# Splitting the thirteen gathered tiles of a chunk 4, 3, 3, 3 over its four groups of samples, with the pieces of each engine's slots in another order

## The chip, the core and the metric

The kernel runs on one core of one Trainium2 chip. The metric is the device time of one execution in microseconds; the profile shows one execution, engine by engine.

## What is computed

For each of 512 samples, 26 rows of 64 numbers are gathered from 26 embedding tables. Each row is projected to 128 channels and normalised, the 26 rows are mixed into 32, each of the 128 channels is normalised over those 32, and the 32 vectors and a projection `x` of the dense features are multiplied pairwise. The 528 products go through a linear layer and a normalisation, and then, beside the dense features, through three layers of a perceptron.

```python
x = layer_norm(dense_t @ Wd.T, gd, bd)
y = layer_norm(jnp.einsum('bnd,ed->bne', sparse_t, Ws), gs, bs)
y = jnp.einsum('bne,pn->bep', y, Wsi)
y = layer_norm(y, gsi, bsi)
y = jnp.swapaxes(y, 1, 2)
T = jnp.concatenate([x[:, None, :], y], axis=1)
Z = jnp.einsum('bnd,bmd->bnm', T, T)
Zflat = Z[:, TRIL_I, TRIL_J]
out = layer_norm(Zflat @ Wl.T, gl, bl)
...
h = jnp.maximum(h @ W_top1 + b_top1, 0.0)
h = jnp.maximum(h @ W_top2 + b_top2, 0.0)
y = h @ W_top3
```

## The kernel before, in words

The 512 samples are eight chunks of 64. A chunk is 64 x 26 = 1664 rows, which are thirteen tiles of 128 rows; tile t of a chunk holds rows 128t to 128t + 127. GpSimd (POOL) gathers the tiles in order, one indirect DMA for each (L307). One tile, the last of chunk 4, is fetched row by row from SyncE's queue instead.

A chunk is worked on as four groups of 16 samples. Group w needs 3.25 tiles, beginning at tile 3.25w. `GROUP` says which tiles are prepared in which of the four steps: tiles 0 to 3, 4 to 7, 8 to 9 and 10 to 12. There are 32 such steps m = 4 x chunk + group. One step goes through these stations:

- `turn_rows(m)` on TensorE (L857) waits for the group's gathers (`gath`) and for `qe_done` of the step before, and transposes its tiles two at a time into `etp`. The pairs come from `pairs(w)`. A group of an odd number of tiles ends in a pair that takes one tile a second time. So four tiles are two transposes, two tiles are one, and three tiles are two.
- `copy_turned(m)` on ScalarE (L657) copies the whole of `etp` to `et`.
- `by_gram(m)` on TensorE (L868) waits for that copy (`et_c`) and multiplies each pair by the Gram matrix. The pair that repeats a tile multiplies 64 columns where the others multiply 128. Each product is two instructions.
- `rows_by_gram`, `variance`, `invert_rows` and `scale_rows` on VectorE (L417, L423, L429, L435) and `std_of_rows` on ScalarE (L662) make the scaled rows `es`.
- `mix_rows(m)` on TensorE (L886) mixes 26 rows to 32, `copy_u(m)` on ScalarE (L667) copies, and `to_channels(m)` on TensorE (L900) projects onto channels, on top of what `seed(m)` (ScalarE, L632) wrote.
- `square_channels` (L673) and `std_of_channels` (L677) on ScalarE, `squares_of_channels` (L441), `invert_channels` (L446) and `scale_channels` (L451) on VectorE normalise the channels into `T`.
- `products(m)` on TensorE (L926) waits for `T` (`t_ok`) and multiplies pairwise, and `copy_products(m)` on ScalarE (L685) copies the result to `zs`.

Eight steps make a block of 128 samples, on which the upper layers run: `turn_first` and `turn_second` (VectorE, L463, L471), `turn_tiles` (L938), `turn_five` (L947), `out_products` (three parts, L957), `out_five` (L961), `turn_out` (L1008), `first_layer` (L1019), `second_layer` (L1047), `third_layer` (L1056).

The engines run a software pipeline of slots n = 0 to 37. In slot n TensorE does `to_channels(n - 3)`, `mix_rows(n - 2)`, `turn_rows(n)`, `products(n - 4)` and `by_gram(n)`, with pieces of the upper layers at distances given by `block_at(n, d)`, which is true once in eight slots: distance d falls in the slots with n mod 8 = (d + 3) mod 8. Extra pieces run early: `turn_x`, `sums_of_x`, `hidden_dense` (L1084) and `shift_weights` (L1101, slots 4 to 8). Within a slot each engine's order is written out by hand as a list of `if` statements, and every engine executes its list strictly in order. `keep_clock` is a number of dummy matmuls near the end.

In the text T(n), G(n), P, V and M stand for `turn_rows`, `by_gram`, `products`, `to_channels` and `mix_rows` of slot n.

Of the kernel before, what the change touches and what calls it, by code (L numbers as in the profile page):

```python
# [48 lines left out]

GROUP = [(0, 4), (4, 8), (8, 10), (10, 13)]  # L50

# [39 lines left out]
def tower(nc, tables, ids, lone_ids, consts, hot, wst, wsi_rows, gs, bs, pair_shifts, wlt,  # L91
          dense_t, wdt, gd, bd, gl, bl, w1, b1, w2, b2, w3, out):
    ctx = ExitStack()
    with ctx:  # L94
# [218 lines left out]
        def _(dve):  # L313
# [217 lines left out]
            build_mix(3)  # L531
            for n in range(SLOTS):
                k = block_at(n, 3)
# [5 lines left out]
                k = block_at(n, 9, LAST - 1)  # L539
                if k is not None:  # L540
                    add_dense(k)
                if 0 <= n - WLM_SLOT < NQ:
                    low_weights(n - WLM_SLOT)
                if n == N + 3:
                    scale_out(LAST - 1)
                if n == N + 2:
                    moments_of_out(LAST - 1)
                k = block_at(n, 7, LAST - 1)
                if k is not None:
                    scale_out(k)  # L550
                if n == N - 1:
                    low_features(LAST - 1)
                if 0 <= n - 1 < N:
                    rows_by_gram(n - 1)
                if 0 <= n - 4 < N:
                    invert_channels(n - 4)
                if n == 0:
                    pair_coefficients(0)
                if 0 <= n - 1 < N:
                    variance(n - 1)  # L560
                if 0 <= n - 4 < N:
                    scale_channels(n - 4)
                if 0 <= n - 1 < N:
                    invert_rows(n - 1)
                if n == 1:
                    pair_coefficients(1)
# [5 lines left out]
                k = block_at(n, 1)  # L572
                if k is not None:
                    turn_first(k, 0)
# [4 lines left out]
                k = block_at(n, 1)  # L579
                if k is not None:  # L580
                    turn_first(k, 1)
            dve.wait_ge(z_t, LAST)
# [19 lines left out]
        def _(act):  # L602
# [137 lines left out]
            for n in range(SLOTS):  # L740
                if 0 <= n - 4 < N:
                    std_of_channels(n - 4)
                k = block_at(n, 9, LAST - 1)
                if k is not None:
                    relu_first(k)
                if 0 <= n - WLM_SLOT < NQ:
# [5 lines left out]
                if n == 0:  # L752
# [4 lines left out]
                if 0 <= n - 3 < N:  # L757
                    square_channels(n - 3)
# [3 lines left out]
                if 0 <= n - 1 < N:  # L762
                    std_of_rows(n - 1)
                if n == N + 2:
                    std_of_out(LAST - 1)
                if 0 <= n - 2 < N:
                    copy_u(n - 2)
                if n < N:
                    copy_turned(n)
                if n % NW == NW - 1 and n < N:  # L770
                    put_x(n // NW)
                if 0 <= n - 2 < N:
                    seed(n - 2)
                k = block_at(n, 3)
# [5 lines left out]
                if n == 1:  # L780
                    copy_sums()
                k = block_at(n, 7, LAST - 1)
                if k is not None:
                    affine(k, 0)
                for i in range(1, len(HD) // 2):
                    if n == HD[2 * i + 1]:
                        copy_hidden(i)
# [6 lines left out]
                k = block_at(n, 9, LAST - 1)  # L794
                if k is not None:
                    relu_second(k)
                k = block_at(n, 7, LAST - 1)
                if k is not None:
                    affine(k, 1)
                k = block_at(n, 7, LAST - 1)  # L800
                if k is not None:
                    affine(k, 2)

# [20 lines left out]
        def _(pe):  # L824
# [283 lines left out]
            for n in range(SLOTS):  # L1108
                if 0 <= n - W5_SLOT < NT:
                    shift_weights(n - W5_SLOT)  # L1110
                if 0 <= n - 3 < N:
                    to_channels(n - 3)
                if 0 <= n - 2 < N:
                    mix_rows(n - 2)
                if n == N + 1:
                    out_five(LAST - 1).then_inc(o_done, 1)
                if n == 0:
                    turn_x()
# [4 lines left out]
                if n < N:  # L1123
                    turn_rows(n)
                k = block_at(n, 7, LAST - 1)
                if k is not None:
                    turn_out(k)
                k = block_at(n, 5, LAST - 1)
                if k is not None:
                    out_products(k, 2)  # L1130
                k = block_at(n, 9, LAST - 1)
                if k is not None:
                    second_layer(k, 0)
                k = block_at(n, 3)
                if k is not None:
                    turn_tiles(k, 0)
                if n == N + 3:
                    keep_clock(1)
                k = block_at(n, 9, LAST - 1)
                if k is not None:  # L1140
                    second_layer(k, 1).then_inc(m2_done, 1)
                if n == 1:
                    sums_of_x()
                if n == N - 1:
                    out_products(LAST - 1, 0)
                if n == N - 1:
                    out_products(LAST - 1, 1)
                if n == N + 0:
                    out_products(LAST - 1, 2)
# [4 lines left out]
                k = block_at(n, 4, LAST - 1)  # L1154
                if k is not None:
                    out_products(k, 0)
                k = block_at(n, 4, LAST - 1)
                if k is not None:
                    out_products(k, 1)
# [3 lines left out]
                k = block_at(n, 3)  # L1163
                if k is not None:
                    turn_tiles(k, 1)
# [3 lines left out]
                if n == N + 2:  # L1169
                    keep_clock(4)  # L1170
                if 0 <= n - 4 < N:
# [5 lines left out]
                    products(n - 4)  # L1177
                if n < N:
# [4 lines left out]
                for at, slot in enumerate(HD):  # L1183
                    if n == slot:
                        hidden_dense(at)

# [88 lines left out]
```

## Time and profile before

| | us |
|---|---|
| median of 3 runs | 168.81 (168.36 to 170.68) |
| the profiled execution, its own time | 168.31 |
| span of that execution in the trace | 166.5 |
| TensorE matmul busy | 152.7 (92%) |
| VectorE busy | 112.4 (68%) |
| ScalarE busy | 100.1 (60%) |
| GpSimd busy | 98.3 (59%) |

The span runs from the first to the last instruction of the trace; the execution's own time has 1.8 us more around it. "Busy" of TensorE is that of matmuls whose ends are modelled, so a text that needs what one group of them costs takes the distance from its start to the start of the group after it.

### The profile page before, as it was taken

What the parts mean: (1) busy time and instruction counts of PE and PEld (TensorE: products, weight loads), DVE (VectorE), ACT (ScalarE), POOL (GpSimd) and SP (SyncE); (2) the same over time, 40 slices, a digit from 0 to 9 for tenths busy, and PEclk for the clock granted to TensorE, in tenths of its full rate; (3) what the DMA queues carried; (4) which work ended last, traced back from release to release, by engine and by line L of the source; (5) the groups of instructions that cost most, each with busy time, mean ns of one, the idle gap of its engine ahead of it and who ended that gap; (6) DMA issues with size and microseconds to landing.
All of it is one profiled execution on the core that took longest, in us unless ns stands there. A gap on an engine that the chain in (4) does not pass through costs nothing.

```text
span 166.5 us, 5662 instructions
## 1 busy us (share of the span) xinstructions
PE 152.7 (92%) x2155; PEld 118.0 (71%) x2155; DVE 112.4 (68%) x319; ACT 100.1 (60%) x292; POOL 98.3 (59%) x107
## 2 busy tenths in 40 slices
PE   7398798898888997999999999999999899989994
PEld 6184454565567776877789888767998777779883
DVE  3627562657878979956975898569488766985520
ACT  3201335677878786765796689558767766653221
POOL 3777777777777777777777777777777600000000
PEclk9956999999999999999999999999999999999999
DMA  5831137111742111111111111111111100000000
GB/s 126 290 98 26 26 68 308 25 32 33 203 167 31 29 24 37 29 24 34 25 28 29 34 28 24 31 28 28 32 28 24 35 0 4 2 6 4 0 0 0
DMA packets 6609, 8.32 MB, mean 50 GB/s; under 512 B 3395, under 2 KB 4293, under 8 KB 6454
## 3 DMA queue, kind: packets, MB, share of 16 engines
q0 software_dynamic: 3296, 3.38, 10.3%
q1 hardware_dynamic: 2998, 4.41, 8.4%
q8 instruction: 17, 0.28, 0.7%
q10 hardware_dynamic: 288, 0.17, 0.4%
q14 instruction: 10, 0.08, 0.1%
HBM read 7.95 MB, written 0.00 MB: 48 GB/s over the span
## 4 chain that ended last, share of the span: by engine, by line
POOL 56%; issue 18%; PE 17%; DMA 3%; DVE 1%; ACT 1%; POOLq 1%
POOL emb L307 56%; DMA emb<-in_tables,idx 2%; PE ps L957 2%; PE ps L1019 2%; PE ps L1029 2%; PE ps L979 2%; PE ps L886 1%; PE ps L900 1%; PE ps L1039 1%; DMA ids_sb<-in_ids 1%; PE ps L1047 1%; PE ps L926 1%; PE ps L1008 1%; POOLq L94 1%; PE ps L1056 1%
## 5 line engine op out<-in xcount | busy, mean ns | idle before, releaser
L307 POOL DMA_INDIRECT emb<-in_tables,idx x103 | 98.1, 952 | 33.7 <-issue 31.1
L673 ACT ACTIVATE vsq<-ps 128x512 f32<-128x512 f32 x32 | 19.2, 599 | 14.3 <-PE ps L900 13.9
L886 PE MATMUL ps<-mix,es 128*64 128x64 f32 (+5 forms) x320 | 25.3, 280 | 0.0
L886 PEld LDWEIGHTS ps<-mix,es 128*64 128x64 f32 x320 | 19.9, 136 | 5.3 <-DVE es L435 0.8
L868 PE MATMUL ps<-gram,et 128*128 128x128 f32 (+1 forms) x112 | 20.6, 300 | 3.1 <-ACT et L657 2.7
L900 PE MATMUL ps<-u,wg 64*128 64x128 f32 x256 | 22.9, 297 | 0.2
L900 PEld LDWEIGHTS ps<-u,wg 64*128 64x128 f32 x256 | 16.8, 186 | 7.5 <-issue 5.0
L451 DVE TENSOR_TENSOR T<-ps,r 128x512 f32<-128x512 f32 x32 | 21.8, 680 | 0.1
L441 DVE TENSOR_REDUCE ss<-vsq 128x16 f32<-128x512 f32 x32 | 21.1, 659 | 0.0
L632 ACT ACTIVATE ps<-shift 128x512 f32<-128x512 f32 x32 | 19.2, 600 | 0.0
L868 PEld LDWEIGHTS ps<-gram,et 128*128 128x128 f32 x112 | 14.9, 190 | 5.5 <-ACT et L657 4.5
L926 PEld LDWEIGHTS ps<-T 128*32 128x32 f32 x1024 | 12.2, 110 | 9.3 <-issue 8.7
L417 DVE TENSOR_TENSOR qe<-ps,emb 128x256 f32<-128x256 f32 (+2 forms) x32 | 11.7, 366 | 10.5 <-PE ps L868 10.4
L685 ACT ACTIVATE zs<-ps 128x136 f32<-128x136 f32 x32 | 9.1, 283 | 13.9 <-PE ps L926 13.8
L926 PE MATMUL ps<-T 128*32 128x34 f32 x1024 | 15.2, 198 | 2.2 <-issue 2.2
L857 PE MATMUL ps<-const_sb,emb 128*128 128x128 f32 x56 | 12.9, 300 | 0.8 <-DMA emb<-in_tables,idx 0.5
L657 ACT ACTIVATE et<-ps 128x256 f32<-128x256 f32 x32 | 12.2, 381 | 2.4 <-PE ps L857 2.4
L667 ACT ACTIVATE u<-ps 128x256 f32<-128x256 f32 x32 | 12.0, 376 | 0.1
L435 DVE TENSOR_TENSOR es<-emb,rstd 128x256 f32<-128x256 f32 (+2 forms) x32 | 11.5, 361 | 0.0
L429 DVE RECIPROCAL rstd<-std 128x4 f32<-128x4 f32 (+2 forms) x32 | 5.4, 169 | 7.7 <-ACT std L662 6.8
L423 DVE TENSOR_REDUCE var<-qe 128x4 f32<-128x256 f32 (+2 forms) x32 | 10.5, 329 | 0.1
L662 ACT ACTIVATE std<-var,eps 128x4 f32<-128x4 f32 (+2 forms) x32 | 9.3, 291 | 1.2 <-DVE var L423 1.1
(137 smaller groups left out, 220.0 us busy)
## 6 DMA issues: line engine op xcount, KB each, us to landing
emb<-in_tables SPq DMA_DIRECT2D x128, 0.2 KB
emb<-in_tables,idx POOLq DMA_INDIRECT x103, 2.4
wl_sb<-in_wlt SPq DMA_DIRECT2D x1, 1280.0 KB, 6.4
w_sb<-in_w SPq DMA_DIRECT2D x2, 512.0 KB, 4.8
w_sb<-in_w SPq DMA_DIRECT2D x1, 768.0 KB
dn<-in_dense_t SPq DMA_DIRECT2D x1, 512.0 KB, 3.8
wsi_sb<-in_wsi_rows SPq DMA_DIRECT2D x1, 208.0 KB, 3.3
hot_sb<-in_hot SPq DMA_DIRECT2D x1, 160.0 KB
```

The lines of the kernel that those rows point to most:

```text
L307: nc.gpsimd.indirect_dma_start(emb[:, c, t, :], None, tables, bass.IndirectOffsetOnAxis(ap=idx[:, at:at + 1], axis=0),).then_inc(gath[c][w ...
L441: nc.vector.tensor_reduce(ss[:, m % 2, :], vsq[:, m % 2, :].rearrange("p (s q) -> p s q", s=WIN), AX.X, ALU.add).then_inc(ss_ok, 1)
L451: nc.vector.tensor_tensor(T[:, c % 2, WIN * w:WIN * (w + 1), 2:C].rearrange("p (h s) q -> p h s q", h=2), vp[m % 2].rearrange("p h (s q) - ...
L632: nc.scalar.activation(vp[m % 2].rearrange("p h (s q) -> p h s q", s=HALF), shift[:, :].unsqueeze(1).unsqueeze(1).broadcast_to([P, 2, HALF ...
L657: nc.scalar.activation(et[:, m % 2, :, :], etp, ACT.Copy).then_inc(et_c, 1)
L667: nc.scalar.activation(u[:, m % 2, :], up, ACT.Copy).then_inc(u_copied, 1)
L673: nc.scalar.activation(vsq[:, m % 2, :].rearrange("p (h c) -> p h c", h=2), vp[m % 2], ACT.Square).then_inc(sq_ok, 1)
L857: last = nc.tensor.transpose(etp[:, i, :], emb[:, c, t:t + 2, :].rearrange("p t d -> p (t d)"), ident)
L868: last = nc.tensor.matmul(qp[:, at:at + 2 - lone, :], et[:, m % 2, i, :], gram[:, D * lone:], start=True, stop=True)
L886: last = nc.tensor.matmul(up[D * h:D * h + D, PROJ * s0:PROJ * (s0 + ns)], es[:, c % 2, t, :], mix[:, t, at:at + ns, :].rearrange("p b q - ...
L900: last = nc.tensor.matmul(vp[m % 2][:, h, at:at + HP // 2], wg[rows, :], u[rows, m % 2, at:at + HP // 2], start=False, stop=(at > 0), skip ...
L926: last = nc.tensor.matmul(gp[32 * j:32 * j + 32, C * g:C * (g + 1)], T[:, c % 2, s, 2:C], T[:, c % 2, s, :], start=True, stop=True)
```

## The change

The second group loses tile 7 and the third gains it. Groups 1, 2 and 3 of a chunk have now three tiles each, so two transposes and two products each (one of them of 64 columns). A chunk has eight pairs where it had seven.

```diff
-GROUP = [(0, 4), (4, 8), (8, 10), (10, 13)]
+GROUP = [(0, 4), (4, 7), (7, 10), (10, 13)]
```

The lists of all three compute engines are put in another order; nothing is added to them or taken from them. TensorE's list in a slot, before and after (pieces that exist in few slots in brackets):

- before: [shift_weights] V M [turn_x] [first_layer 0, 1] T [turn_out] [out_products 2] [second_layer] [turn_tiles 0] [keep_clock 1] [sums_of_x] [first_layer 2, 3] [out_products 0, 1] [out_five] [turn_tiles 1] [keep_clock 4] [turn_five] [third_layer] P G [keep_clock 1, turn_out of the last but one] [hidden_dense]
- after: [sums_of_x] V M [out_products 2] T [out_products 0] [turn_tiles 0, a slot earlier] [keep_clock 1, a slot earlier] [second_layer 0] [turn_out] [first_layer 0, 1] [out_products 1] [turn_tiles 1] [first_layer 2, 3] [second_layer 1] [out_five] [keep_clock 4] [turn_x] [shift_weights] G [turn_five] [third_layer] P [hidden_dense] [keep_clock 1, turn_out of the last but one]

The lines of TensorE's list that matter most:

```diff
             for n in range(SLOTS):
-                if 0 <= n - W5_SLOT < NT:
-                    shift_weights(n - W5_SLOT)
+                if n == 1:
+                    sums_of_x()
                 if 0 <= n - 3 < N:
                     to_channels(n - 3)
                 if 0 <= n - 2 < N:
                     mix_rows(n - 2)
+                k = block_at(n, 5, LAST - 1)
+                if k is not None:
+                    out_products(k, 2)
...
+                if n < N:
+                    turn_rows(n)
+                k = block_at(n, 4, LAST - 1)
+                if k is not None:
+                    out_products(k, 0)
+                k = block_at(n, 2)
+                if k is not None:
+                    turn_tiles(k, 0)
+                if n == N + 2:
+                    keep_clock(1)
...
                 if n == 0:
                     turn_x()
...
+                if 0 <= n - W5_SLOT < NT:
+                    shift_weights(n - W5_SLOT)
                 if n == N + 5:
                     first_layer(LAST - 1, 0)
                     first_layer(LAST - 1, 1)
-                if n == N + 2:
-                    keep_clock(4)
+                if n < N:
+                    by_gram(n)
...
                     products(n - 4)
-                if n < N:
-                    by_gram(n)
```

ScalarE: `copy_turned(n)` comes before `copy_u(n - 2)`, and in slot 0 before `affine_x`; `square_channels` comes before `wlm_hi`; `copy_hidden` goes to the end of the slot.

```diff
-                if n == 0:
-                    affine_x()
...
+                if n < N:
+                    copy_turned(n)
+                if 0 <= n - 2 < N:
+                    copy_u(n - 2)
...
+                if n == 0:
+                    affine_x()
```

VectorE: `variance(n - 1)` comes ahead of `invert_channels(n - 4)`; `low_weights` behind `scale_channels`; both parts of `turn_first` ahead of `invert_rows(n - 1)`; `pair_coefficients(1)` in slot 1 ahead of `rows_by_gram(0)`.

```diff
+                if n == 1:
+                    pair_coefficients(1)
...
+                if 0 <= n - 1 < N:
+                    rows_by_gram(n - 1)
+                if 0 <= n - 1 < N:
+                    variance(n - 1)
...
+                k = block_at(n, 1)
+                if k is not None:
+                    turn_first(k, 0)
+                k = block_at(n, 1)
+                if k is not None:
+                    turn_first(k, 1)
                 if 0 <= n - 1 < N:
                     invert_rows(n - 1)
```

## Rows read from the trace of the kernel before

**Rows 1.** The page: busy time of the engines, share, instructions.
```profile
PE 152.7 (92%) x2155; PEld 118.0 (71%) x2155; DVE 112.4 (68%) x319; ACT 100.1 (60%) x292; POOL 98.3 (59%) x107
```

**Rows 2.** TensorE's waits: line, releaser, us in total, times, longest.
```profile
PE ps L857 <- DMA emb<-in_tables,idx: 0.5, 1, 0.5
```

**Rows 3.** The gathers alone: duration min/median/max in ns, first and last start.
```profile
L307 POOL DMA_INDIRECT emb<-in_tables,idx x103: 940/944/1164, 3.0 to 131.2; - x103
...
DMA to landing us min/median/max: 2.3/2.4/3.9
```

**Rows 4.** Timeline of TensorE, slot 25 and the head of slot 26: start, length.
```profile
111.75 0.44 PE L857 MATMUL ps<-const_sb,emb 128*128 128x128 f32 x2
112.12 0.46 PE L926 MATMUL ps<-T 128*32 128x34 f32 x32
112.66 0.71 PE L868 MATMUL ps<-gram,et 128*128 128x128 f32 x4
113.31 0.71 PE L900 MATMUL ps<-u,wg 64*128 64x128 f32 x8
...
114.66 0.33 PE L857 MATMUL ps<-const_sb,emb 128*128 128x128 f32 x1
...
115.72 0.49 PE L868 MATMUL ps<-gram,et 128*128 128x128 f32 x2
116.15 0.72 PE L900 MATMUL ps<-u,wg 64*128 64x128 f32 x8
```

**Rows 5.** Timeline of slot 3, in which no products exist yet, TensorE and ScalarE.
```profile
29.82 0.44 PE L857 MATMUL ps<-const_sb,emb 128*128 128x128 f32 x2
...
30.29 0.38 ACT L657 ACTIVATE et<-ps 128x256 f32<-128x256 f32 x1
...
30.73 0.66 PE L868 MATMUL ps<-gram,et 128*128 128x128 f32 x4 [0.47 <-ACT et L657]
```

**Rows 6.** Timeline of TensorE in slot 27, a group of three tiles.
```profile
120.64 0.46 PE L926 MATMUL ps<-T 128*32 128x34 f32 x32
121.03 0.66 PE L868 MATMUL ps<-gram,et 128*128 128x128 f32 x4
121.62 0.60 PE L900 MATMUL ps<-u,wg 64*128 64x128 f32 x6
```

**Rows 7.** Timeline of TensorE at slots 0, 5, 9, 13.
```profile
18.67 0.71 PE L868 MATMUL ps<-gram,et 128*128 128x128 f32 x4 [0.98 <-ACT et L657]
...
38.22 0.46 PE L926 MATMUL ps<-T 128*32 128x34 f32 x32 [0.43 <-issue]
...
52.39 0.44 PE L857 MATMUL ps<-const_sb,emb 128*128 128x128 f32 x2
...
64.80 0.41 PE L857 MATMUL ps<-const_sb,emb 128*128 128x128 f32 x2 [0.29 <-DVE qe L417]
```

**Rows 8.** Timeline of ScalarE in slot 0, and of VectorE in slot 1.
```profile
17.57 0.78 ACT L648 ACTIVATE xt<-ps,vec 128x512 f32<-128x512 f32 x1 [0.61 <-PE ps L1072]
...
22.04 0.18 DVE L429 RECIPROCAL rstd<-std 128x4 f32<-128x4 f32 x1 [1.75 <-ACT std L662]
```

**Rows 9.** Timeline of TensorE: the transposes of slots 17 and 23.
```profile
80.51 0.44 PE L857 MATMUL ps<-const_sb,emb 128*128 128x128 f32 x2
...
102.63 0.44 PE L857 MATMUL ps<-const_sb,emb 128*128 128x128 f32 x2
```

**Rows 10.** Timeline of TensorE: slot 30 and the transposes of slot 31.
```profile
131.27 0.33 PE L857 MATMUL ps<-const_sb,emb 128*128 128x128 f32 x1 [0.53 <-DMA emb<-in_tables,idx]
131.43 0.64 PE L938 MATMUL ps<-const_sb,ZT 128*128 128x128 f32 x4
132.00 0.46 PE L947 MATMUL ps<-const_sb,ZT 128*32 128x128 f32 x8
132.24 0.49 PE L926 MATMUL ps<-T 128*32 128x34 f32 x32
...
134.48 0.44 PE L857 MATMUL ps<-const_sb,emb 128*128 128x128 f32 x2
```

More of the change, by code:

```diff
@@ L745, in _ @@
                     relu_first(k)
+                if 0 <= n - 3 < N:
+                    square_channels(n - 3)
                 if 0 <= n - WLM_SLOT < NQ:
@@ L756, in _ @@
                     std_of_out(k)
-                if 0 <= n - 3 < N:
-                    square_channels(n - 3)
+                if 0 <= n - 1 < N:
+                    std_of_rows(n - 1)
+                if n < N:
+                    copy_turned(n)
+                if 0 <= n - 2 < N:
+                    copy_u(n - 2)
                 if n == W5_SLOT + NT:
@@ L761, in _ @@
                     nc.scalar.activation(wl5[:, :], fp, ACT.Copy).then_inc(a_w5, 1)
[L762 to L767, printed above, removed]
-                if n < N:
-                    copy_turned(n)
                 if n % NW == NW - 1 and n < N:
                     put_x(n // NW)
+                if n == 0:
+                    affine_x()
                 if 0 <= n - 2 < N:
                     seed(n - 2)
+                k = block_at(n, 7, LAST - 1)
+                if k is not None:
+                    affine(k, 0)
+                k = block_at(n, 7, LAST - 1)
+                if k is not None:
+                    affine(k, 1)
                 k = block_at(n, 3)
@@ L779, in _ @@
                     affine(LAST - 1, 1)
-                if n == 1:
-                    copy_sums()
+                k = block_at(n, 9, LAST - 1)
+                if k is not None:
+                    relu_second(k)
+                if n == N + 2:
+                    std_of_out(LAST - 1)
                 k = block_at(n, 7, LAST - 1)
                 if k is not None:
[L784 to L787, printed above, removed]
+                    affine(k, 2)
                 if 0 <= n - 4 < N:
@@ L793, in _ @@
                         copy_y(block_at(n, THIRD_AT, LAST - 1))
[L794 to L802, printed above, removed]
+                for i in range(1, len(HD) // 2):
+                    if n == HD[2 * i + 1]:
+                        copy_hidden(i)
             act.wait_ge(t_ok, N)
@@ L1114, in _ @@
                     mix_rows(n - 2)
+                k = block_at(n, 5, LAST - 1)
+                if k is not None:
+                    out_products(k, 2)
                 if n == N + 1:
                     out_five(LAST - 1).then_inc(o_done, 1)
-                if n == 0:
-                    turn_x()
+                if n < N:
+                    turn_rows(n)
+                k = block_at(n, 4, LAST - 1)
+                if k is not None:
+                    out_products(k, 0)
+                k = block_at(n, 2)
+                if k is not None:
+                    turn_tiles(k, 0)
+                if n == N + 2:
+                    keep_clock(1)
+                k = block_at(n, 9, LAST - 1)
+                if k is not None:
+                    second_layer(k, 0)
+                k = block_at(n, 7, LAST - 1)
+                if k is not None:
+                    turn_out(k)
                 k = block_at(n, 8, LAST - 1)
@@ L1122, in _ @@
                     first_layer(k, 1)
-                if n < N:
-                    turn_rows(n)
-                k = block_at(n, 7, LAST - 1)
+                if n == N - 1:
+                    out_products(LAST - 1, 0)
+                k = block_at(n, 4, LAST - 1)
                 if k is not None:
[L1127 to L1133, printed above, removed]
+                    out_products(k, 1)
                 k = block_at(n, 3)
                 if k is not None:
[L1136 to L1149, printed above, removed]
+                    turn_tiles(k, 1)
                 k = block_at(n, 8, LAST - 1)
@@ L1153, in _ @@
                     first_layer(k, 3).then_inc(m1_done, 1)
-                k = block_at(n, 4, LAST - 1)
+                k = block_at(n, 9, LAST - 1)
                 if k is not None:
[L1156 to L1159, printed above, removed]
+                    second_layer(k, 1).then_inc(m2_done, 1)
                 k = block_at(n, 5, LAST - 1)
@@ L1162, in _ @@
                     out_five(k).then_inc(o_done, 1)
-                k = block_at(n, 3)
-                if k is not None:
-                    turn_tiles(k, 1)
+                if n == N + 2:
+                    keep_clock(4)
+                if n == N + 0:
+                    out_products(LAST - 1, 2)
+                if n == 0:
+                    turn_x()
+                if 0 <= n - W5_SLOT < NT:
+                    shift_weights(n - W5_SLOT)
                 if n == N + 5:
@@ L1177, in _ @@
                     products(n - 4)
-                if n < N:
-                    by_gram(n)
+                for at, slot in enumerate(HD):
+                    if n == slot:
+                        hidden_dense(at)
                 if n == N + 2:
```

50 lines of the change are left out of this document (18 added, 32 removed).

## The prediction

> **What bounds the kernel now.** I read the page first: matmuls are busy for 92% of the span and no other engine for more than 68% [rows 1]. The chain that ended last, however, runs through the gathers for 56% of the span, so there are two candidates, and the next view has to choose. In TensorE's waits only one transpose ever waited for a gather, 0.5 us, in slot 30 [rows 2, 10]. The gathers are 103 in number from 3.0 to 131.2 us, one every 1.25 us, and land 2.3 to 3.9 us after issue [rows 3]. So tile 12 of the last chunk, issued at 131.2, can't be used before about 133.5, and T(31) starts at 134.48 [rows 10]. The two streams end within 1 us of each other. TensorE sets the time, and right behind it stands a floor: whatever T(31) gains, it gains at most 1.0 us, since the gathers wait for no engine.
>
> Where TensorE's time goes I read from starts in the timeline, as matmul ends are modelled. A slot without upper-layer work is the clearest [rows 4]: T at 111.75, P 112.12, G 112.66, V 113.31, and the next T at 114.66. That is 0.37 + 0.54 + 0.65 + 1.35 (V and M) = 2.91 us. P alone takes 0.39 (120.64 to 121.03 in [rows 6]), so 0.15 us of the 0.54 is G's wait for `et`. What matters is the distance T to G: the transposes must finish, ScalarE must copy, and only then can G start. Slot 3, where no products exist, shows this distance bare: transposes at 29.82, copy at 30.29, G at 30.73, so 0.91 us [rows 5], of which the transposes themselves occupy 0.2. Anything that stands between T and G in the list is free up to 0.7 us. That is the fact on which the prediction turns.
>
> **The change, part by part.** I follow T(n) from slot to slot. Before, T(3) is at 29.82, T(9) at 52.39, T(13) at 64.80, T(17) at 80.51, T(23) at 102.63, T(31) at 134.48 [rows 5, 7, 9, 10]. Slot times given without a group are differences of such starts in the same view.
>
> *The eighth pair.* Per chunk, group 1 goes from four tiles to three: its G from 0.64 to 0.59 us (113.31 - 112.66 against 121.62 - 121.03) [rows 4, 6]. Group 2 goes from two tiles to three: G from 0.43 (116.15 - 115.72) to 0.59 [rows 4, 6], and one transpose more, 0.04 us by the distance to the next group (0.16 for one, 0.20 for two, where other work follows). The columns multiplied stay 832 a chunk. Net 0.15 us a chunk, 1.2 us in all; it is contained in the slot times below, not added. ScalarE and VectorE handle the same number of elements in the same number of instructions, so nothing there. These rows show the pair inside a stream, which is where it will stand.
>
> The Trainium skill (TensorE: Matmul & The Clock Gate, Back-to-back issue gap) puts the sustained spacing of 128-column matmuls at about 81 ns; the eight instructions of V take 0.64 us, 80 ns each, so the trace agrees there. By the page's figure the pair (three instructions) would be an estimated 0.24 us, 1.9 us in all, and the total 0.7 us higher than mine.
>
> *G ahead of P.* In the new list nothing stands between T and G in a slot without other work, so G starts 0.91 us after T and P no longer fills that time. Slots 17 and 25 become 0.91 + 0.59 + 0.39 + 1.35 = 3.25 instead of 2.91: +0.35. Slots 18 and 26 have `turn_out` between T and G, 0.5 us: T(26) to G was 1.06 with P inside [rows 4], and becomes the 0.91 wait with P behind; with the second pair +0.4. Slots 21 and 29 get the first `turn_tiles` from the slot after, two transposes, 0.27 us (half of the 0.57 in [rows 10]), too little to fill 0.7: +0.5. Slots 22 and 30 lose it and keep the second `turn_tiles`; `turn_five` (0.24) and P stand behind G: 0.91 + 0.59 + 0.24 + 0.42 + 1.40 = 3.56 instead of 3.20: +0.35. In the slots with `first_layer`, `second_layer` and `out_products` between T and G (23, 19, 20, 15) and with `out_five` (16, 24) the cover is longer than 0.7 us, and they come out even; pieces that move past a T only move time between two neighbours. So six slots 17 to 22 cost +1.6. Slots 25 to 30 cost the same less the 0.6 us that slot 30's transpose lost to its late gather, which a later T no longer meets: +1.0. Slots 13 to 16: the two waits in slot 13 (T 0.29 us for `qe` [rows 7], P 0.6) are covered, and slot 14 pays: together +0.2.
>
> *Slots 9 to 12* are all bare. They took 12.41 us (2.8 to 3.3 each) and become 4 x 3.25 = 13.0; both parts of `turn_first` (1.8 us of VectorE) now stand ahead of `scale_rows` in slot 12, so `mix_rows` of slot 13 waits for them, about 0.3: together +0.9 to +1.0.
>
> *Where the new list gains.* In slots 4 to 8 `shift_weights` (0.95 us) moves from the head of the slot into the space between T and G, and P, which waited for `T` there (0.43 us idle in slot 5 [rows 7]), comes behind G. Slots 3 to 8 took 22.57 us. Now: 2.8 for slot 3, which loses `shift_weights` to behind T(4); slot 4 is 0.2 + 0.95 + 0.55 + 0.39 + 1.37 = 3.45; in slots 5 to 8 ScalarE does `wlm_hi` (0.72) between `square_channels` and `copy_turned`, which puts G 1.4 after T instead of 1.15, so 3.7 each. Sum 21.05: -1.5. In slot 0, G waited 1.37 us after T (18.67 against 17.30), since ScalarE did `affine_x`, 0.78 us, before the copy [rows 7, 8]; now the copy comes first and `turn_x` stands in the gap. In slot 1 `sums_of_x` leaves the gap, which opens by 0.7; slot 2 pays the pair. Together -0.35. I take VectorE's `pair_coefficients(1)`, some 1.7 us now ahead of `rows_by_gram(0)`, at nothing: VectorE idled 1.75 us waiting for `std` in slot 1 [rows 8], and `hidden_dense` (1.7) and `sums_of_x` (1.2) stand between G(0) and T(1). Without that cover it costs up to 1.2 us. SyncE's queue gets its two releases (`et_t` 1 and 6) a little earlier; the weights that hang on them are first needed many slots later.
>
> *The end.* Behind T(31) the list is the same but for one dummy matmul group that moves from ahead of the last P to ahead of the P before. `T` for the last P is ready at about that moment, so nothing is gained; the P before is 0.27 later, and ScalarE's `std_of_channels` behind its copy: +0.1.
>
> **Sum**: -0.35 - 1.5 + 1.0 + 0.2 + 1.6 + 1.0 + 0.1 = +2.0 us (slots 23 and 24 even). T(31) moves from 134.5 to 136.4. The profiled execution's 168.31 becomes 170.3; it was 0.5 under the median of the runs, so the median goes from 168.81 to 170.8 (+1.2%). A change under 2%, 3.4 us here, is about what this kernel's measurement can't tell from none.
>
> The terms that the trace doesn't show: slot times of an order that never ran. The wait T to G is bounded by 0.7 idle us in each bare slot (slot 3's, which I took) and by the 0.15 that a plain slot idles now; with the second value in all ten slots the penalty of 17 to 22, 25 to 30 and 9 to 12 drops from 3.6 to the pair alone, 0.9. I take the first, as slot 3 is the only row of the new order. The gain of slots 0 to 8 is bounded by nothing and by 2.5 (P's and G's waits all gone).
>
> **Rivals.** (1) *The floor.* TensorE keeps pace after all, the early gain is whole, and T(31) starts as soon as the last gather has landed: 133.5 to 134.2. For it: T(31) starts 3.3 us after its last gather's issue, against 2.4 for the median landing [rows 3, 10], so TensorE isn't far from the gathers, and with three tiles in group 1 the gathers of that group are ready 1.25 us earlier. Against: T(31) would have to run without the gaps of slot 3. Time: 168.81 - 0.6 = 168.2, at the least 167.8. The Trainium skill (Perfetto Trace Analysis, Identifying the Most-Contended Engine) holds that matmul occupancy is no measure of headroom and that weight loads are; those stand at 71% here, and by that rule the idle gaps would vanish in slack, which is this rival. (2) *The early gain fails.* VectorE or ScalarE holds the slots 0 to 8 at their present length: `wlm_hi` ahead of `copy_turned`, or `pair_coefficients(1)` ahead of the first `qe`, delays every G behind it. Its point: it decides if `copy_turned` in slots 5 to 8 starts over 0.9 us after T, where `shift_weights` no longer covers it. Then the 1.85 is lost and the later penalty stands: +3.9, 172.7, slower by over 2%. For it: ScalarE's list is a strict order, and `copy_turned` follows the square, `wlm_hi` and `std_of_rows` there. Against: ScalarE is busy 60% of the span only [rows 1], and in slot 0 to 3 it mostly waited. (3) *The reordering does not do what the list says*, since waits for `t_ok` now stand behind G and V's seed is late: V in a bare slot needs `seed`, which now follows two copies, done 1.7 us after T, against V at 1.9. If it slips by 0.2 in ten slots: +4, the same time as (2).
>
> **How the numbers follow.** The forecast, +0.9 to +3.4: 0.56. The floor, with everything up to +0.9: 0.24, within 2% as well save 0.03 for a gain in the tail on top. Rivals 2 and 3: 0.20 together, of which 0.18 beyond 2%. Faster 0.03, same 0.79, slower 0.18. The range goes from the floor's 167.8 to rival 2's 172.7.
>
> **What the profile after should show.** T to G of 0.9 us in slots 9 to 12, 17 and 25, with the wait put on `et`; G on three tiles 0.59; slots 4 to 8 at 3.4 to 3.8 us; T(9) near 50.5, T(13) 64, T(23) 102.7, T(31) 136.4; no transposes waiting for a gather; 32 us from T(31) to the end. Wrong if T(31) is at 134.5 or less, if T(9) isn't ahead of 52.4, or if VectorE shows up as releaser of M or V over many slots.

## The result and the profile after

The new kernel takes 169.13 us (median of 20 runs) against 168.06 for the kernel before (20 runs, same chip): ratio 1.0061, 95% interval 1.004 to 1.0081. It is slower by 1.0 us; the forecast was slower by 2.0. (By the yardstick of 2% that the prediction uses the two kernels count as equal, and the interval still excludes 1.) The profiled execution has a span of 167.7 us against 166.5, so +1.2. The 168.81 that stood ahead of the prediction came from three runs and was 0.7 above the median of twenty.

Busy times on the page of the new kernel, to set beside [rows 1]. 24 matmul instructions were added, and the busy share of matmuls fell: TensorE stands idle more often. (About 0.6 of the 1.3 us by which its busy time fell is due to the granted clock at the start and not to the change, see "Smaller terms" below: the run of the exchange alone, with the same list up to there and the full clock, is busy for 14.7 of the first 21 us, and the kernel before for 15.3.)
```profile
PE 151.4 (90%) x2179; PEld 120.2 (72%) x2179; DVE 118.8 (71%) x319; ACT 100.1 (60%) x292; POOL 98.7 (59%) x107
```

TensorE's waits (line, releaser, us in total, times, longest). The wait of `by_gram` (L868) for ScalarE's copy stands at the top with fifteen cases; waits for gathers are two, where [rows 2] had one of 0.5.
```profile
PE ps L868 <- ACT et L657: 5.8, 15, 0.6
...
PE ps L857 <- DMA emb<-in_tables,idx: 0.8, 2, 0.5
PE ps L900 <- ACT ps L632: 0.7, 2, 0.4
```
The first of these rows in the kernel before:
```profile
PE ps L868 <- ACT et L657: 2.7, 5, 1.0
```

Slot 17 in TensorE's timeline, to set beside the bare slot 25 of [rows 4]. From the transposes to `by_gram` it is 0.91 us with nothing between, as slot 3 had shown [rows 5]; the slot takes 3.24 us where it took 2.91.
```profile
80.12 0.44 PE L857 MATMUL ps<-const_sb,emb 128*128 128x128 f32 x2
81.03 0.66 PE L868 MATMUL ps<-gram,et 128*128 128x128 f32 x4 [0.47 <-ACT et L657]
81.62 0.46 PE L926 MATMUL ps<-T 128*32 128x34 f32 x32
82.01 0.72 PE L900 MATMUL ps<-u,wg 64*128 64x128 f32 x8
...
83.36 0.44 PE L857 MATMUL ps<-const_sb,emb 128*128 128x128 f32 x2
```

Starts of the transposes of slots 9, 13 and 31, to set beside [rows 7, 10]: 2.4 us ahead at T(9), 0.8 ahead at T(13), 1.3 behind at T(31).
```profile
50.02 0.44 PE L857 MATMUL ps<-const_sb,emb 128*128 128x128 f32 x2
...
63.96 0.44 PE L857 MATMUL ps<-const_sb,emb 128*128 128x128 f32 x2
...
135.81 0.44 PE L857 MATMUL ps<-const_sb,emb 128*128 128x128 f32 x2
```

T(n) all along, in us. The columns are the length of each stretch before, its change in the profile, what was forecast, and the change between the two kernels when neither ever waits for a gather (the runs with gathers spared, below).

| stretch | before | change | forecast | gathers spared |
|---|---|---|---|---|
| start to T(9) | 52.39 | -2.4 | -1.85 | see below |
| T(9) to T(13) | 12.41 | +1.5 | +1.0 | +1.5 |
| T(13) to T(17) | 15.71 | +0.45 | +0.2 | -0.15 |
| T(17) to T(23) | 22.12 | +1.15 | +1.6 | +1.15 |
| T(23) to T(25) | 9.12 | -0.35 | 0 | -0.35 |
| T(25) to T(31) | 22.73 | +0.95 | +1.0 | +1.15 |
| T(31) to the end | 32.0 | -0.1 | +0.1 | -0.15 |
| sum | 166.5 | +1.2 | +2.05 | |

### The profile page after: what moved, and what is told of

It reads as the page before. It is cut to its first block, busy times and chain, and to the rows that moved or that the text cites. A ratio compares the mean times of both kernels' runs of the same rounds, so it can differ in the third digit from the quotient of the medians.

```text
span 167.7 us, 5710 instructions
## 1 busy us (share of the span) xinstructions
PE 151.4 (90%) x2179; PEld 120.2 (72%) x2179; DVE 118.8 (71%) x319; ACT 100.1 (60%) x292; POOL 98.7 (59%) x107
## 4 chain that ended last, share of the span: by engine, by line
POOL 53%; PE 22%; issue 18%; DMA 3%; DVE 1%; ACT 1%; POOLq 1%
POOL emb L307 53%; DMA emb<-in_tables,idx 2%; PE ps L886 2%; PE ps L1047 2%; PE ps L900 2%; PE ps L957 2%; PE ps L1019 2%; PE ps L1029 2%; PE ps L979 2%; PE ps L926 2%; PE ps L868 1%; PE ps L1039 1%; DMA ids_sb<-in_ids 1%; PE ps L1056 1%; PE ps L857 1%
## 5 line engine op out<-in xcount | busy, mean ns | idle before, releaser
L868 PEld LDWEIGHTS ps<-gram,et 128*128 128x128 f32 x128 | 17.2, 190 | 14.1 <-ACT et L657 13.7
L868 PE MATMUL ps<-gram,et 128*128 128x128 f32 (+1 forms) x128 | 20.3, 281 | 6.1 <-ACT et L657 5.8
L900 PE MATMUL ps<-u,wg 64*128 64x128 f32 x256 | 22.9, 297 | 0.7 <-ACT ps L632 0.7
L632 ACT ACTIVATE ps<-shift 128x512 f32<-128x512 f32 x32 | 19.5, 608 | 0.0
L900 PEld LDWEIGHTS ps<-u,wg 64*128 64x128 f32 x256 | 16.9, 186 | 3.0 <-issue 1.7
L417 DVE TENSOR_TENSOR qe<-ps,emb 128x192 f32<-128x192 f32 (+1 forms) x32 | 11.7, 366 | 5.4 <-PE ps L868 5.1
L857 PE MATMUL ps<-const_sb,emb 128*128 128x128 f32 x64 | 13.8, 297 | 1.1 <-DMA emb<-in_tables,idx 0.8
L446 DVE RECIPROCAL r<-sd 128x16 f32<-128x16 f32 x32 | 8.0, 249 | 7.0 <-ACT sd L677 6.6
L423 DVE TENSOR_REDUCE var<-qe 128x3 f32<-128x192 f32 (+1 forms) x32 | 11.8, 370 | 1.1
L435 DVE TENSOR_TENSOR es<-emb,rstd 128x192 f32<-128x192 f32 (+1 forms) x32 | 11.7, 365 | 0.1
L677 ACT ACTIVATE sd<-ss,eps 128x16 f32<-128x16 f32 x32 | 9.6, 302 | 0.3 <-DVE ss L441 0.3
```

The source lines that it names most:

```text
L632: nc.scalar.activation(vp[m % 2].rearrange("p h (s q) -> p h s q", s=HALF), shift[:, :].unsqueeze(1).unsqueeze(1).broadcast_to([P, 2, HALF ...
L857: last = nc.tensor.transpose(etp[:, i, :], emb[:, c, t:t + 2, :].rearrange("p t d -> p (t d)"), ident)
L868: last = nc.tensor.matmul(qp[:, at:at + 2 - lone, :], et[:, m % 2, i, :], gram[:, D * lone:], start=True, stop=True)
L900: last = nc.tensor.matmul(vp[m % 2][:, h, at:at + HP // 2], wg[rows, :], u[rows, m % 2, at:at + HP // 2], start=False, stop=(at > 0), skip ...
```

## Experiments

Each ratio is to the kernel before, in runs on the same chip. T, G, P, V and M are named as before.

**Regrouping alone.** The kernel before with its own order and only this line changed:
```diff
-GROUP = [(0, 4), (4, 8), (8, 10), (10, 13)]
+GROUP = [(0, 4), (4, 7), (7, 10), (10, 13)]
```


> The kernel before with the tiles grouped 4, 3, 3, 3 and its own order. The pair alone: by_gram of group 2 grows from 0.43 to 0.59, that of group 1 falls from 0.64 to 0.59, one transpose more; T(31) 0.9 to 1.2 us later less what slot 30 loses of its wait for a gather (0.5): total 0.4 to 1.2 us over the kernel before. Theory C' (the pair is hidden in slack, as TensorE isn't the bound): no change, within 0.2 us.

Measured: 169.53 us, ratio 1.0067 (1.0039 to 1.0094), so +1.1 us. The eighth pair costs about what the prediction gave it (1.2). In the profile of this run no transpose waited for a gather; T(1) to T(31) grew by 0.7 us although the late gather of the kernel before, which had cost slot 29 some 0.65 us, is gone, so TensorE's slots give the pair 1.3 us. The ratio also means that the new order, on top of the new grouping, costs nothing measurable: 1.0061 against 1.0067. The prediction gave the order +0.8.

**New order, old grouping.**
```diff
-GROUP = [(0, 4), (4, 7), (7, 10), (10, 13)]
+GROUP = [(0, 4), (4, 8), (8, 10), (10, 13)]
```


> The new kernel's order with the tiles grouped 4, 4, 2, 3 as before. Theory A with the pair at 0.15 us a chunk: T(31) 0.8 to 1.2 us earlier than in the new kernel, total level with the kernel before (168.0 to 168.4). Theory B (the pair is the whole cost): the same sign, but slots 17 and 25 fall to 2.9. By a rival in which the earlier readiness of group 1 (tile 7 no longer needed) is worth something, waits for gathers grow in slots 13, 17, 25 and 29, and part of the gain is given back: 168.5 to 169.

Measured: ratio 1.0043 (1.0006 to 1.0079). That is 0.7 us over the kernel before, where the first expectation had it level; it fits the third, that longer waits for gathers give back part of the gain. In the new order the regrouping costs 0.2% where it cost 0.67% in the old, though the intervals overlap. How long the old grouping waits for gathers is read below, in another order.

**G behind P in every slot**, the rest as in the new kernel.
```diff
-                if n < N:
-                    by_gram(n)
...
                     products(n - 4)
+                if n < N:
+                    by_gram(n)
```


> The new kernel with by_gram put back behind products in every slot; all else as in the new kernel, eighth pair included. Theory A (the gap between the transposes and by_gram, filled by nothing in bare slots, is the main cost): slots 9 to 12, 17 and 25 fall from 3.25 to 3.7 us to about 2.9 to 3.0, slots 18, 21, 22 lose 0.2 to 0.4 each, and T(31) comes from 135.8 to near the floor of the last gather, 133.6 to 134.6; total 0.4 to 1.3 us under the kernel before. Theory B (the eighth pair is the cost, the order is neutral): slots stay where they are within 0.1, total 0.6% over the kernel before. Theory C (filled slots got shorter because by_gram is followed by products and not by to_channels): slot pairs 15+16, 19+20, 23+24 lengthen by 0.2 to 0.4 us each.

Measured: 169.1 us, ratio 1.0035 (1.0008 to 1.0061), an interval that overlaps that of the new kernel. In the slots Theory A's sign is right, its size isn't: slot 17 fell only from 3.24 to 3.13, slots 9 to 12 from 13.94 to 13.26, and T(31) is at 135.56 and not at 133.6 to 134.6. TensorE in slot 17 of this run:
```profile
80.10 0.44 PE L857 MATMUL ps<-const_sb,emb 128*128 128x128 f32 x2
80.76 0.46 PE L926 MATMUL ps<-T 128*32 128x34 f32 x32 [0.22 <-issue]
81.15 0.66 PE L868 MATMUL ps<-gram,et 128*128 128x128 f32 x4
81.87 0.71 PE L900 MATMUL ps<-u,wg 64*128 64x128 f32 x8
```
and ScalarE in the same slot:
```profile
80.58 0.38 ACT L657 ACTIVATE et<-ps 128x256 f32<-128x256 f32 x1
80.86 0.38 ACT L667 ACTIVATE u<-ps 128x256 f32<-128x256 f32 x1
81.12 0.61 ACT L632 ACTIVATE ps<-shift 128x512 f32<-128x512 f32 x1
```
Behind the gap stood a second one. P waits 0.22 for `T`, and V (L900) starts at 81.87, just after `seed` (L632) ends at 81.73, since ScalarE now does both copies ahead of it. Theory C held as well: with P ahead, the slot pairs 15+16 and 19+20 are 9.12 and 9.93 us instead of the new kernel's 8.77 and 9.53. So G ahead of P is worth 0.35 to 0.4 us in two filled slots.

**G behind P in bare slots only.**
```diff
+BARE = (9, 10, 11, 12, 13, 14, 17, 18, 21, 22, 25, 26, 29, 30)
...
-                if n < N:
+                if n < N and n not in BARE:
                     by_gram(n)
...
                     products(n - 4)
+                if n in BARE:
+                    by_gram(n)
```


> The new kernel with by_gram behind products only in the slots that have under 0.7 us of other work between transposes and by_gram: 9 to 14, 17, 18, 21, 22, 25, 26, 29, 30. Theory A: those slots shorten as in the run with all slots changed, and the filled ones keep the new kernel's shorter times, so T(31) would be 1 us or more earlier than there if the gathers allowed it; they don't, so the total is the floor's: 167.0 to 167.6 against 168.06 before. Theory B: 0.6% over the kernel before. If the floor is not real, the total goes below 166.8.

Measured: 168.64 us, ratio 1.0015 (0.9982 to 1.0047). TensorE's order got better, and waits for gathers took the gain, in four slots instead of two:
```profile
PE ps L858 <- DMA emb<-in_tables,idx: 2.0, 4, 0.9
```

**Five gathers spared**, in three orders and one variant. The floor was now the question. These kernels read tile 12 of five chunks as 128 neighbouring rows of the tables, with one plain DMA each, so those rows are not the ones that the ids name; everything downstream does its full work.
```diff
+SPARED = (1, 2, 3, 5, 6)
...
+            for c in SPARED:
+                sp.dma_start(emb[:, c, TILES - 1, :], tables[P * c:P * c + P, :]).then_inc(spared_in[c], 16)
...
-                    for t in range(t0, t1 - (w == NW - 1 and c in LONE)):
+                    for t in range(t0, t1 - (w == NW - 1 and c in LONE + SPARED)):
```
The kernel before:


> The kernel before with GpSimd spared five of its 103 gathers (tile 12 of chunks 1, 2, 3, 5 and 6 is read as 128 neighbouring rows of the tables by one plain DMA instead, so those rows are not the ones asked for; all engines' work on them stays). GpSimd's stream then ends 6 us earlier and no transpose should wait for it. Theory F (the gathers are a floor that takes part of every gain): the kernel before gains its 0.5 us wait in slot 30 and what its other executions lose to late landings, 0.5 to 1.0 us, and its runs spread less. Theory without a floor: no change, within 0.2 us.

The new kernel:


> The new kernel with the same five gathers spared. Theory F: it gains the 0.8 us of its two waits for gathers, 168.2 to 168.6, so that against the kernel before with the same sparing it is still 0.5 to 1.0 us slower: the difference of the two orders on TensorE alone. Rival (the loss of the new order is its gather waits, not its own slots): the two spared kernels are equal within 0.2 us.

G behind P in bare slots:


> The new order with by_gram behind products in bare slots, gathers spared as above. With the gathers in the way it had four waits, 2.0 us, and was level with the kernel before. Theory F: 1.5 to 2.0 us faster than with all gathers, 166.6 to 167.2, and faster than the spared kernel before. Without a floor: as with all gathers, 168.6.

The same, with ScalarE's order in the bare slots back as well:
```diff
+                if n in BARE:
+                    copy_u(n - 2)
                 if n < N:
                     copy_turned(n)
-                if 0 <= n - 2 < N:
+                if 0 <= n - 2 < N and n not in BARE:
                     copy_u(n - 2)
```


> As the last, and in the bare slots ScalarE does copy_u ahead of copy_turned as the kernel before does, so that seed, and with it to_channels, is 0.3 us earlier. Theory S (with products ahead of by_gram, what holds a bare slot at 3.1 to 3.2 us is to_channels waiting for seed): slots 10, 12, 17 and 25 fall to 2.9, twelve bare slots give 1 to 2.5 us together. Rival (products waiting for T from VectorE holds them): no change within 0.3 us.

Measured: 167.96, 168.97, 167.15 and 166.59 us; ratios to the unspared kernel before 0.9975 (0.9949 to 1.0001), 1.0025 (0.9995 to 1.0054), 0.9923 (0.9891 to 0.9955), 0.9901 (0.9869 to 0.9933). None of the four had a transpose that waited for a gather. Before and new still differ by 1.0 us (their two intervals just touch), so the loss of the new kernel isn't its gather waits but TensorE's own slots; the rival of the second run falls. Sparing gives 0.25% to the kernel before, 0.35% to the new one and 0.9% to the mixed order: the quicker the order, the more the gathers take. (In the profile of the spared kernel before, the first `shift_weights` waited 1.4 us, in all likelihood for its weights, as the view names no releaser, so the start up to T(9) isn't compared in the table above; by the medians the sum is +1.0.)

For the last step, slot 11 of the third run,
```profile
57.34 0.44 PE L865 MATMUL ps<-const_sb,emb 128*128 128x128 f32 x2
...
58.25 0.66 PE L876 MATMUL ps<-gram,et 128*128 128x128 f32 x4
59.32 0.71 PE L908 MATMUL ps<-u,wg 64*128 64x128 f32 x8 [0.41 <-ACT ps L637]
```
and of the fourth:
```profile
57.33 0.44 PE L867 MATMUL ps<-const_sb,emb 128*128 128x128 f32 x2
...
58.24 0.66 PE L878 MATMUL ps<-gram,et 128*128 128x128 f32 x4
59.03 0.72 PE L910 MATMUL ps<-u,wg 64*128 64x128 f32 x8
```
V's wait for `seed` (0.41) is gone. Slots 9 to 11 fell by 0.3 each, slot 12 rose by 0.3, and slot 17 stayed at 3.19. Theory S holds for three slots and not for the later ones. The medians differ by 0.6 us where 1 to 2.5 was expected, and the two intervals overlap.

**The same order with all gathers**, and with the old grouping.


> The new kernel, computing all of it, with by_gram behind products in the fourteen slots with little between transposes and by_gram, and in those ScalarE's copy_u ahead of copy_turned. With five gathers spared this order ran 166.6, 1% under the kernel before. Theory F (gathers are a floor at T(30) and T(31)): 167.4 to 168.2 with all gathers, faster than the kernel before by 0.2 to 0.5%, and three or more waits for gathers in the profile. Without a floor: 166.6.

> The order of the first run of this call with tiles grouped 4, 4, 2, 3. The pair's 1.1 us goes, but group 1 needs tile 7 again, whose gather is 1.25 us later. If the regrouping pays for itself once the order is quick enough to run into the gathers: equal within 0.2% to the same order with 4, 3, 3, 3, with longer waits for gathers. If the pair is a pure cost: 0.5% faster.

Measured: 168.36 us, ratio 0.9993 (0.996 to 1.0025), and 168.57 us, 0.9991 (0.9957 to 1.0026). An order that is 1% faster with spared gathers is level with the kernel before when it has to wait for them; the expected 0.2 to 0.5% did not show. TensorE's waits with the new grouping,
```profile
PE ps L860 <- DMA emb<-in_tables,idx: 1.3, 3, 0.5
```
and with the old one:
```profile
PE ps L860 <- DMA emb<-in_tables,idx: 2.7, 3, 1.4
```
With the new grouping a fourth wait belongs with the three:
```profile
80.30 0.44 PE L860 MATMUL ps<-const_sb,emb 128*128 128x128 f32 x2 [0.72 <-DVE T L452]
```
The view puts it down to VectorE, but `turn_rows` doesn't wait for `T`, and the gather issued at 76.7 took 3.6 us to land, so until 80.3. That makes 2.0 us against 2.7, so in these two profiles the regrouping saves 0.7 us of waiting against 1.1 to 1.3 us of work. The old grouping lost on the clock as well. After its longest wait (1.39 us, up to 63.83) TensorE worked without a break, and from 66 to 69 us it was granted 0.50 of its clock, the lower level of 1.2 GHz; V of slot 13 took 1.07 us instead of 0.65:
```profile
65.46 1.14 PE L903 MATMUL ps<-u,wg 64*128 64x128 f32 x8
66.53 1.33 PE L889 MATMUL ps<-mix,es 128*64 128x160 f32 x10
```
The ratios are equal: here the regrouping pays for its eighth pair and no more. How often the clock falls in this way was not measured. No kernel that computes everything came out measurably faster than the kernel before.

**`shift_weights` back at the head of the slot**, in the new kernel.
```diff
             for n in range(SLOTS):
+                if 0 <= n - W5_SLOT < NT:
+                    shift_weights(n - W5_SLOT)
...
-                if 0 <= n - W5_SLOT < NT:
-                    shift_weights(n - W5_SLOT)
```


> The new kernel with shift_weights back at the head of slots 4 to 8, as in the kernel before; nothing else. The prediction's step on the early slots: slots 3 to 8 grow from 20.7 to 22 or more, as the gap between transposes and by_gram opens by 0.7 in five slots: T(9) at 52 to 53.5 instead of 50.0; carried to the end it gives 1.5 to 3 us, less what the waits for gathers give back (0.8): 170.0 to 171.5. Rival (the gathers are behind TensorE there, so an early gain is lost later): T(31) and the total as in the new kernel, 169.1.

Measured: 173.49 us, ratio 1.0275 (1.0218 to 1.0332), against the new kernel's 1.0061: 3.6 us over it, above my range. (The medians differ by 4.4, but they come from two sets of runs in which the kernel before differed by 0.7.) T(9) is at 54.99 instead of 50.02, and slots 3 to 8 take 25.2 us, where the new kernel takes 20.7 and the kernel before 22.6. Slot 5 on TensorE:
```profile
37.94 0.44 PE L857 MATMUL ps<-const_sb,emb 128*128 128x128 f32 x2
39.07 0.66 PE L868 MATMUL ps<-gram,et 128*128 128x128 f32 x4 [0.70 <-ACT et L657]
...
40.05 1.12 PE L1101 MATMUL ps<-wl_sb,mm 128*128 128x512 f32 x2
41.11 0.72 PE L900 MATMUL ps<-u,wg 64*128 64x128 f32 x8
...
42.46 0.33 PE L857 MATMUL ps<-const_sb,emb 128*128 128x128 f32 x1
```
and in the new kernel:
```profile
36.05 0.44 PE L857 MATMUL ps<-const_sb,emb 128*128 128x128 f32 x2
36.33 1.02 PE L1101 MATMUL ps<-wl_sb,mm 128*128 128x512 f32 x2
37.19 0.66 PE L868 MATMUL ps<-gram,et 128*128 128x128 f32 x4
...
39.52 0.44 PE L857 MATMUL ps<-const_sb,emb 128*128 128x128 f32 x2
```
The 0.95 us piece fills the gap completely: 4.52 against 3.47 us. T to G is 1.13 without it, as `wlm_hi` delays the copy, and the piece itself takes 1.06 at the head and 0.86 in the gap. The other half of the lesson is in the 25.2: with `shift_weights` at the head, the rest of the new order makes these slots 2.6 us longer than in the kernel before. The gain that the prediction put at 1.5 is the difference of 4.5 us won and 2.6 lost, measured as 1.85.

**The exchange alone**: the kernel before, old grouping and old order, with G ahead of P in the eight filled slots.
```diff
+FILLED = (15, 16, 19, 20, 23, 24, 27, 28)
...
+                if n in FILLED:
+                    by_gram(n)
                 if 0 <= n - 4 < N:
                     products_copied(n - 4)
...
-                if n < N:
+                if n < N and n not in FILLED:
                     by_gram(n)
```


> The kernel before, 4, 4, 2, 3 and its own order, with by_gram ahead of products in the eight slots that have long pieces between transposes and by_gram (15, 16, 19, 20, 23, 24, 27, 28). Theory C (this exchange is what shortened the filled slots of the new kernel): each pair 15+16, 19+20, 23+24, 27+28 falls by 0.35 us, T(31) by up to 1.4, less the gathers' floor: 167.4 to 168.0. Rival (they got shorter because upper-layer pieces run undivided): the pairs stay as before within 0.1, total as before.

Measured: the pairs 15+16 and 19+20 fell from 9.12 and 8.53 us to 8.72 and 8.14, so Theory C, and the rival falls for most of it. (The other two pairs hold waits for gathers and aren't compared.) The total misses the expected 167.4 to 168.0 by its ratio, 0.9973 (0.9935 to 1.0011), which can't be told from the kernel before; there were three waits for gathers, 1.3 us, where that kernel had one of 0.5. Slot 20 of the kernel before,
```profile
92.03 1.95 PE L1047 MATMUL ps<-h,w_sb 128*128 128x128 f32 x16
93.91 0.46 PE L926 MATMUL ps<-T 128*32 128x34 f32 x32
94.30 0.71 PE L868 MATMUL ps<-gram,et 128*128 128x128 f32 x4
94.94 0.72 PE L900 MATMUL ps<-u,wg 64*128 64x128 f32 x8
```
and of this run:
```profile
91.50 1.95 PE L1048 MATMUL ps<-h,w_sb 128*128 128x128 f32 x16
93.28 0.61 PE L869 MATMUL ps<-gram,et 128*128 128x128 f32 x4
93.82 0.46 PE L927 MATMUL ps<-T 128*32 128x34 f32 x32
94.21 0.71 PE L901 MATMUL ps<-u,wg 64*128 64x128 f32 x8
```
From `second_layer` to V it is 2.91 us in the one and 2.71 in the other, with the same instructions and no wait in either. The 0.2 lies in two passages: `second_layer` to the next group 1.88 or 1.78, `by_gram` to the next 0.64 or 0.54.

## Why the prediction was wrong in size

**What held.** TensorE's own slots set the time; the gap from T to G is 0.91 us wherever nothing stands in it; the eight bare slots from 17 on (17, 18, 21, 22 and the same four of the next block) cost what was worked out for them (slot 17 +0.35, 18 +0.4, 21 +0.5, 22 +0.35; measured +0.33, +0.41, +0.48, +0.37, after taking `first_layer`'s move out of 18); the pair costs 1.1 us by the ratio and 1.3 in the slots, forecast 1.2. For the pair, the estimate of 1.9 us from the Trainium skill (TensorE: Matmul & The Clock Gate, Back-to-back issue gap) was too high, and the measurement decides. The early gain came, -2.4 against -1.85, and its mechanism was the one named, by the run that took it away; its size holds some luck, as told under the smaller terms.

**The step that failed** reads: "In the slots with `first_layer`, `second_layer` and `out_products` between T and G (23, 19, 20, 15) and with `out_five` (16, 24) ... they come out even". They don't. The four pairs 15+16, 19+20, 23+24 and 27+28 became 0.35 to 0.45 us shorter each, 1.6 us in all, the larger part of the order's cost in the bare slots of 17 to 30. I had priced each group by its distance to the next one in the old order and taken that distance to belong to the group. It belongs to the passage: 0.1 us less when G follows a long piece, 0.1 less when P and not V follows G. With 1.6 us taken off, 17 to 23 and 25 to 31 come to +1.15 each, and 13 to 17 to -0.15: the spared runs have these values.

**Smaller terms.** Slots 9 to 12 cost 1.5 and not 1.0: in slot 9 V waited 0.3 for `seed`, behind a copy (`wl5`) that I had not put in, and in slot 12 M waited 0.33 for `es`, which was forecast. The end gave 0.2 more. The early slots gave 0.5 more, and that is partly luck. Slots 3 to 8 took 20.7 us and not 21.05: 3.5 in slots 5 to 8 where 3.7 was forecast, since the copy let G start 1.14 after T and not 1.4, against 3.35 in slot 3 where 2.8 was, since V waited 0.41 there for `seed`. The rest lies ahead of T(1) and belongs to this pair of profiles. T(1) to T(9) is 29.4 to 29.5 us in all six profiles whose lists are the new kernel's up to there, 2.0 under the 31.45 of the kernel before, but T(1) itself lies anywhere from 20.59 (the new kernel's) to 21.98. The profile before, whose T(1) is at 20.94, had been granted 0.50 of the clock from 9 to 15 us, the lower level, after TensorE had idled for 2.47 us; the profile of the new kernel had the full clock there:
```profile
12.00:16.00 4.00, 4.00 (x12) 0.59 0.13 25
```
```profile
12.00:16.00 4.00, 3.30 (x15) 1.00 0.12 25
```
(stretch, its length, matmul busy time, granted clock, DMA share, GB/s; first before, then after.) In the kernel before this cost next to nothing: the run of the exchange alone, whose list is the same up to slot 14, had the full clock and T(9) at 52.31, 0.1 earlier. The new kernel with gathers spared had the lower clock, and T(9) at 50.46 instead of 50.02; but the clock alone doesn't place T(1), which was at 21.11 in a run with the full clock (`shift_weights` at the head).

**Gathers.** "No transposes waiting for a gather" failed. The new kernel had two such waits, in slots 15 and 28:
```profile
71.35 0.44 PE L857 MATMUL ps<-const_sb,emb 128*128 128x128 f32 x2 [0.51 <-DMA emb<-in_tables,idx]
...
124.28 0.44 PE L857 MATMUL ps<-const_sb,emb 128*128 128x128 f32 x2 [0.33 <-DMA emb<-in_tables,idx]
```
The single gather that was issued 3.6 us before the first of these:
```profile
L307 POOL DMA_INDIRECT emb<-in_tables,idx x1: 944/944/944, 67.8 to 67.8; - x1
...
DMA to landing us min/median/max: 3.6/3.6/3.6
```
It landed when T(15) began; the one behind T(28) was issued at 120.4 and took 3.8, and the one behind the wait of slot 30 in the kernel before took 3.7. All gathers of the new kernel together, set beside [rows 3]:
```profile
DMA to landing us min/median/max: 2.3/2.4/6.0
```
The one of 6.0 us was issued at 23.4, and nothing waited for it. My floor was drawn with the median for the last tile alone; it stands under every T that follows its last gather's issue by less than about 4 us. Together the waits make about 1.0 us more than forecast in this profile. The sum of the corrections, -1.6 + 0.5 - 0.5 - 0.2 + 1.0, is -0.8: from the forecast 2.05 to the 1.2 of the profile. Two misses cancel in part here, which is luck: the filled slots were priced 1.6 us too high, and waits for late gathers were put at nothing in the new kernel. Where no gather is waited for, that luck is gone: by the same steps the spared kernels would have differed by some 2.6 us (2.05 and the 0.6 of slot 30), and they differ by 1.0.

**The rivals.** The floor (1) is real, but it isn't what set this result, as the spared kernels differ by the same 1.0 us. The Trainium skill (Perfetto Trace Analysis, Identifying the Most-Contended Engine) has TensorE's headroom judged by the busy share of its weight loads, beside the share of its peak that it reaches. They are 72% busy here, so there is headroom; what the prediction drew from it for this rival, that the gaps would vanish in slack, did not happen, and the gaps in TensorE's list reach the end. Rival 2 did not happen: `wlm_hi` delayed the copy, but `shift_weights` covered the delay, and slot 1, with `pair_coefficients` in its new place, took 4.04 us where it had taken 4.47. Rival 3's place was right, V behind `seed`, with 0.7 us in all (0.41 in slot 3, 0.30 in slot 9).

## What to carry to other kernels

In a list that an engine executes strictly in order, ask of each pair of dependent instructions what stands between them: a piece that fills the round trip through another engine is worth its whole length, here up to 1 us in each of five slots, and the round trip has to be filled on every engine that it passes. Price a step that is moved by passages, from rows where the same two kinds follow each other, not by the mean of the step. And when a stream of gathers runs close behind, draw its floor under every step that uses them and with the late landings that the trace shows (here 3.6 to 3.8 us against a median of 2.4), and expect little of a better order until the stream is quicker: here 1% with five gathers spared, and nothing with all of them.

## What the runs showed of the hardware

- The same matmul groups in another succession take another time with no wait in between: `second_layer`, G and P, up to V, 2.71 or 2.91 us. `first_layer` undivided takes 2.68 us before G and 2.77 before P, in two halves 2 x 1.44. What makes the 0.1 us of a passage was not settled.
- An indirect gather of 128 rows is issued every 1.25 us and lands after 2.3 to 2.5 us as a rule; the slowest of a profile takes 3.5 to 6.1 us. Those of 5 us and more were all issued in the first 50 us, when the weights are fetched as well; the ones that TensorE waited for in the new kernel took 3.6 and 3.8.
- Single profiles of the same list differ in the granted clock. From 9 to 15 us TensorE was granted 0.50 of its clock in the profile before, where it had idled for 2.47 us ahead of 8.4, and 1.00 in that of the exchange alone, whose list is the same there and which idled for 2.17. In the profile of the mixed order with the old grouping it was at 0.50 from 66 to 69 us after a wait of 1.39, and eight matmuls took 1.07 us instead of 0.65.
